# Third layer's attention: output projection moved into the head loop, softmax division after it, weight split moved to GpSimd

## The chip, the cores and the metric

One core of a Trainium2 chip runs the whole program in one launch. The metric is the device time of one execution in microseconds. Five engines work from queues of their own, each strictly in the order of its program: TensorE (PE, its weight loads PEld), VectorE (DVE), ScalarE (ACT), GpSimd (POOL) and SyncE (SP, which issues most DMAs). They meet only at semaphores: an instruction that waits holds up everything behind it on its engine.

## The reference, cut to what matters

Four layers on `x` of 2 x 512 tokens of 256 features. Each layer normalises `x`, computes an attention `s` and a feed-forward `g` from the same normalised `x`, and sets `x = x + s * silu(g)`. The change touches the third layer (`L2` in the names):

```
q = rope(einsum('bim,ghmd->bghid', x, w_aq))      # 16 heads of 128
k = rope(einsum('bim,gmd->bgid', x, w_ak))        # 4 groups, each shared by 4 heads
v = einsum('bim,gmd->bgid', x, w_av)
p = softmax(causal(q k^T * 128**-0.5))
r = einsum('bghij,bgjd,ghdm->bim', p, v, w_ao)    # output projection, summed over heads
E = fp16(gelu(fp16(x) W0^T + bias0)) W1^T + bias1
```

## The kernel before

The third layer's attention, `attention2` in each engine's block, runs over 32 units, a unit being one head of one half of the tokens (512). A unit has four steps, one for each tile of 128 query rows; step `u` is tile `t = u % 4` of unit `u // 4`, with `(t+1)*128` keys. There are 128 steps (`STEPS2`). In step `u` the engines do this.

- PE (`attention2`, L1179 to L1277): `turn(u)` transposes the probabilities of the tile, one 128x128 block at a time (`turn_tile`, L1139), `scores(u + 4)` computes the scores of a later tile (`score_tile`, L1135), a projection follows where the table `EVENT2` has one (`project`, L1190: q or k at L1203 from weights split into two parts, v at L1121), and `values` (`value_tiles`, L1144) follows in a unit's last step. Near the end `output2` (L1242) projects 16 heads at once into 256 features, one tile of tokens at a time: tiles 0 to 3 before the feed-forward, tiles 4 to 7 behind it.
- DVE (L2290): `inverse(u + 2)` takes the reciprocal of the row sums (L2301) and multiplies the probabilities by it (L2303); `maximum(u + 4)` masks the scores in PSUM and takes the row maximum (L2286); `rotate2` applies the rotary embedding to a projected q or k, with three products out of PSUM (L2313, L2316, L2317) and one sum in SBUF (L2319).
- ACT (L1736): `exponent(u + 3)` (L1729), `store_output` of the previous unit in a unit's first step, `store_v` and `store_pt(u)`, which copies the transposed probabilities to SBUF. All copies of ACT have line L1575.
- POOL (L744 to L751) splits the weights of each head's q and each group's k into a high and a low part (L747, L748), and rounds the normalised `x` to fp16 at the end (L750, L751).
- SP (L523) loads the next head's weights when a projection is done, and the weights of the feed-forward when all projections are.

The scores use PSUM banks 0 to 3, the transposes 4 and 5, the values 6, the projections 7 (the first ones 4 to 7). The order of the work is written out by hand: the loops over `u` on PE, DVE and ACT, with the table

```
if w in KV2_UNITS and g + 1 < KV2:  EVENT2[unit * TPB + 1] = ...   # k or v of the next group
if unit + 3 < NH * B:               EVENT2[unit * TPB + 3] = ...   # q, three units ahead
```

Behind the attention DVE splits the two feed-forward weights (`ffn2`, L2545 and L2546), PE runs `ffn2` (L1160 and L1175), ACT the activations, and DVE adds the bias (L2575) and updates `X` in `update`: tiles 0 to 3 from the copy of the projection in `S`, tiles 4 to 7 out of PSUM (L2561, L2563). Then the fourth layer begins on PE with its first projections (L1328, L1323).

Of the kernel before, what the change touches and what calls it, by code (L numbers as in the profile page):

```python
# [21 lines left out]
F16 = mybir.dt.float16  # L22
# [5 lines left out]
B = 2  # L28
# [35 lines left out]
def build(nc, W, out):  # L64
    ctx = ExitStack()
    with ctx:
# [51 lines left out]
        erec = sb("erec", [P, 4])  # L118
        den = sb("den", [P, TPB, GH])
# [141 lines left out]
        h2 = [R1[:, (8 + m) * TOK:(8 + m) * TOK + 256].bitcast(F16) for m in range(8)]  # L261
        gpost2 = [R1[:, (8 + m) * TOK + 256:(8 + m) * TOK + 512] for m in range(NT)]
        OUT_BANK2 = (7, 4, 5, 7, 4, 5, 0, 1)

        x16 = R2[:, 3072:4096].bitcast(F16).rearrange("p (c t) -> p c t", c=DC)
        x16r = rounded("x16r", "R2", 0, [DC, TOK])
        h2r = rounded("h2r", "R1", 0, [8, TOK])[:, :, 0:SEQ]
        WAL, WBL = rounded("wa_low", "W2", 0, [2048]), rounded("wb_low", "W2", 2048, [2048])
        WAH, WBH = rounded("wa_high", "W2", 4096, [2048]), rounded("wb_high", "W2", 6144, [2048])
# [6 lines left out]
        def split_weight(name, inside, first, n):  # L276
# [17 lines left out]
              ("x0", "x1", "identf", "const", "attn0", "ffn0", "ffn0cast", "attn1", "ffn1", "wo23", "ffn2", "ffn3", "stored")}  # L294
# [17 lines left out]
        CORE_A = ("s_ps", "nm", "e_ready", "p_ready", "pt_ps", "pt_sb", "o_ps", "o_used", "pj_ps")  # L312
        corea = [{k: sem(f"{k}_{l + 2}") for k in CORE_A + (() if l == 0 else ("pj_used", "w_parts"))} for l in range(2)]
# [16 lines left out]
        row_max, all_max, tern_cnt, tern_all, fin = (  # L330
            sem(n) for n in ("row_max", "all_max", "tern_cnt", "tern_all", "fin"))
# [74 lines left out]
        EVENT2 = {1: N_FIRST}  # L406
        PJ2.append(("q", 0, 1, 7))
        for unit in range(NH * B):
# [4 lines left out]
            if unit + 3 < NH * B:  # L413
                EVENT2[unit * TPB + 3] = len(PJ2)
                PJ2.append(("q", (unit + 3) % B, (unit + 3) // B, 7))
# [26 lines left out]
        def _(sp):  # L442
# [78 lines left out]
            sp.dma_start(wo23, W["wo2"]).then_inc(ld["wo23"], 16)  # L521
            pj_ps = corea[0]["pj_ps"]
# [15 lines left out]
            sp.dma_start(wa, W["wa2"]).then_inc(ld["ffn2"], 16)  # L538
            sp.dma_start(wb, W["wb2"]).then_inc(ld["ffn2"], 16)
# [13 lines left out]
            sp.dma_start(wa, W["wa3"]).then_inc(ld["ffn3"], 16)  # L553
            sp.dma_start(wb, W["wb3"]).then_inc(ld["ffn3"], 16)
            sp.dma_start(bout, W["bout3"]).then_inc(ld["ffn3"], 16)
            sp.wait_ge(out_ps, NT * 3)
# [16 lines left out]
        def _(pool):  # L573
# [170 lines left out]
            for kind, i in SPLIT2:  # L744
# [4 lines left out]
            pool.wait_ge(ca["s_ps"], NH * TILES)  # L749
            own(pool.tensor_copy(x16, XNT[:, :, :]))  # L750
            pool.tensor_copy(x16r[:, :, :], x16).then_inc(xb_ready, 1)  # L751

# [38 lines left out]
            for k in range(2):  # L791
                pool.wait_ge(row_max, k + 1)
                pool.partition_all_reduce(small[:, 34 + k:35 + k], small[:, 32 + k:33 + k], P,
                                          bass.bass_isa.ReduceOp.max).then_inc(all_max, 1)
            pool.wait_ge(tern_cnt, 4)
            pool.partition_all_reduce(small[:, 44:48], small[:, 40:44], P,
                                      bass.bass_isa.ReduceOp.add).then_inc(tern_all, 1)
            pool.wait_ge(row_max, 3)
            pool.partition_all_reduce(small[:, 57:58], small[:, 56:57], P,
                                      bass.bass_isa.ReduceOp.max).then_inc(all_max, 1)  # L800
# [3 lines left out]
        def _(pe):  # L804
# [343 lines left out]
            def ffn2():  # L1148
# [4 lines left out]
                for b in range(B):  # L1153
                    for m in range(8):
# [3 lines left out]
                        for s in range(2):  # L1158
                            for c in range(DC):
                                ins = mm(PS[m % 2][:, :], wap[s][:, c, m * P:(m + 1) * P],  # L1160
                                         x16r[:, c, b * SEQ:(b + 1) * SEQ], start=s == 0 and c == 0, stop=s == 1 and c == DC - 1)
                        ins.then_inc(f["gu_ps"], 1)
                        if b == 1 and m == 5:
                            ln_transpose(3, (0, 1))
                    pe.wait_ge(s_ready, NT * 2 + TPB)
                    pe.wait_ge(corea[0]["o_used"], NH * B)
# [12 lines left out]
            def attention2():  # L1179
# [33 lines left out]
                def scores(u):  # L1213
                    head, b = u // TILES, u // TPB % B
                    g = head // GROUP
                    pe.wait_ge(qk_ready, max(nth_qk(event_of("q", b, head)), nth_qk(event_of("k", b, g))) + 1)
                    if u >= 4:
                        pe.wait_ge(ca["e_ready"], u - 3)
                    score_tile(u, qs[b], ks2[g % 2][b]).then_inc(ca["s_ps"], 1)

                def turn(u):
                    pe.wait_ge(ca["p_ready"], u + 1)
# [6 lines left out]
                def values(u):  # L1229
                    unit = u // TPB  # L1230
                    b, g = unit % B, unit // B // GROUP
                    pe.wait_ge(ca["pt_sb"], u + 1)
                    pe.wait_ge(v_ready, nth_v(event_of("v", b, g)) + 1)
                    if unit >= 1:
                        pe.wait_ge(ca["o_used"], unit)
                    else:
                        free(2)
                    value_tiles(unit % 2, vv2[g % 2][b]).then_inc(ca["o_ps"], 1)

                def output2(m):  # L1240
# [1536 lines left out]
```

## Time and profile before

| what | us |
|---|---|
| median of three runs | 1247.24 (1245.38 to 1252.27) |
| span of the profiled execution | 1247.1 |
| first turn of the third layer's attention, PE | 477.41 |
| first projection of the fourth layer, PE | 825.35 |

Over the span PE is busy 93%, DVE 59%, ACT 47% and POOL 17%. Line numbers are those of the kernel before. In a timeline row the first number is the start in us from the span's start, the second the duration; brackets hold the idle time of the engine just before and what ended it. A busy PE is modelled from pipelined instructions, so prices of PE are read from starts of neighbouring instructions or from the chain of waits, where each piece ends where the next begins.

### The profile page before, as it was taken

The page shows a single profiled execution, that of the slowest core. Times are in us where ns is not written, and L with a number is a line of the kernel's source. Part 1 is how long each engine was busy: PE and PEld are TensorE (multiplying, and loading weights), DVE is VectorE, ACT ScalarE, POOL GpSimd, SP SyncE. Part 2 cuts the span into 40 slices and gives each one's busy share as a digit, 9 for nine tenths or more (in the row PEclk, how much of TensorE's full clock was granted, in tenths as well). Part 3 has the DMA queues.
Part 4 walks back from the last instruction along what each step waited for, and adds up shares of the span by engine and source line. Part 5 has one row for each costly group of instructions (what it writes and reads, how often), then busy time and mean ns, then how long its engine had stood idle before and what let it go on. Part 6 is the DMA issues. An engine that isn't in the chain of part 4 may idle for free.

```text
span 1247.1 us, 18476 instructions
## 1 busy us (share of the span) xinstructions
PE 1157.1 (93%) x6276; PEld 788.9 (63%) x6276; DVE 732.1 (59%) x2037; ACT 591.5 (47%) x1465; POOL 209.1 (17%) x262
## 2 busy tenths in 40 slices
PE   5989988988999978999999999999999999999999
PEld 4644444523267555666667668877777777776887
DVE  3878726846244378889898853335444444446574
ACT  2735562677822223555555542415555555555140
POOL 3240023521500421010100012010212021110000
PEclk9979999999999998999999999999999999999999
DMA  9001100050222400000000020220000000000001
GB/s 262 5 3 48 49 30 1 18 172 1 101 76 74 169 0 18 14 13 13 13 5 10 9 85 9 80 85 9 26 18 18 17 26 18 18 9 2 0 1 34
DMA packets 26896, 48.66 MB, mean 39 GB/s; under 512 B 3774, under 2 KB 20126, under 8 KB 25734
## 3 DMA queue, kind: packets, MB, share of 16 engines
q1 hardware_dynamic: 24070, 38.13, 9.5%
q0 software_dynamic: 2736, 9.37, 2.6%
q8 instruction: 52, 0.85, 0.3%
q14 instruction: 38, 0.31, 0.1%
HBM read 40.36 MB, written 9.19 MB: 40 GB/s over the span
## 4 chain that ended last, share of the span: by engine, by line
PE 73%; DVE 16%; ACT 6%; issue 4%; POOL 1%; DMA 1%; SPq 0%; ACTq 0%; DVEq 0%; POOLq 0%
PE bank L1144 9%; PE bank L1135 8%; PE bank L1328 8%; PE bank L1139 5%; PE bank L1373 4%; PE bank L1242 4%; PE bank L1323 4%; PE bank L1203 3%; PE bank L1481 2%; PE bank L1037 2%; PE bank L1048 2%; PE bank L1532 2%; PE bank L1499 2%; DVE R L2319 2%; PE bank L957 1%
## 5 line engine op out<-in xcount | busy, mean ns | idle before, releaser
L2286 DVE CUSTOM_DVE_ANT_0 bank<-bank,mask_row 128x128 f32<-128x128 f32 (+3 forms) x256 | 126.8, 496 | 148.4 <-PE bank L1135 147.9
L1575 ACT COPY R<-bank 128x512 f32<-128x512 f32 (+5 forms) x175 | 94.9, 555 | 217.3 <-PE bank L1144 123.5
L1729 ACT ACTIVATE R<-bank,nm 128x128 f32<-128x128 f32 (+3 forms) x256 | 136.3, 532 | 116.4 <-DVE nm L2286 115.2
L1135 PE MATMUL bank<-R 128*128 128x512 f32 (+3 forms) x384 | 135.3, 437 | 0.0
L1139 PE MATMUL bank<-identf,R 128*128 128x128 f32 x640 | 113.0, 276 | 8.4 <-DVE R L2303 8.2
L1575 ACT COPY PT<-bank 128x128 f32<-128x128 f32 (+3 forms) x256 | 108.5, 425 | 24.5 <-PE bank L1139 24.5
L1139 PEld LDWEIGHTS bank<-identf,R 128*128 128x128 f32 x640 | 79.8, 142 | 39.8 <-DVE R L2303 22.3
L1144 PE MATMUL bank<-PT,R 128*128 128x512 f32 (+3 forms) x256 | 74.7, 435 | 5.6 <-ACT PT L1575 5.6
L1144 PEld LDWEIGHTS bank<-PT,R 128*128 128x128 f32 x256 | 47.5, 189 | 34.9 <-issue 15.4
L2188 DVE TENSOR_REDUCE W<-bank 128x1 f32<-128x128 f32 (+3 forms) x128 | 57.0, 485 | 17.8 <-PE bank L913 16.9
L1135 PEld LDWEIGHTS bank<-R 128*128 128x128 f32 x384 | 58.9, 193 | 1.7 <-DVE R L2319 1.1
L2303 DVE TENSOR_SCALAR R<-R,erec 128x128 f32<-128x128 f32 (+3 forms) x128 | 56.4, 441 | 5.2
L1683 ACT ACTIVATE PT<-bank 128x512 f32<-128x512 f32 (+3 forms) x128 | 45.9, 436 | 25.4 <-PE bank L946 25.0
L1373 PE MATMUL bank<-W,R 128*128 128x256 f32 x256 | 55.8, 379 | 0.4 <-ACT R L1575 0.4
L1242 PE MATMUL bank<-W,R 128*128 128x256 f32 x256 | 55.8, 379 | 0.4 <-ACT R L1575 0.4
L2350 DVE TENSOR_SCALAR R<-R,erec 128x128 f32<-128x128 f32 (+3 forms) x128 | 52.8, 413 | 5.1
L1242 PEld LDWEIGHTS bank<-W,R 128*128 128x128 f32 x256 | 48.4, 190 | 7.1 <-issue 0.6
L1373 PEld LDWEIGHTS bank<-W,R 128*128 128x128 f32 x256 | 48.4, 190 | 7.1 <-issue 0.6
L1729 ACT ACTIVATION_READ_ACCUMULATOR R<-bank,nm 128x1 f32 x256 | 50.4, 197 | 0.0
L1037 PE MATMUL bank<-R 96*128 96x512 bf16 x128 | 40.7, 391 | 8.9 <-ACT PT L1696 4.7
L1135 PE MATMUL bank<-W,R 128*128 128x128 f32 (+3 forms) x128 | 45.1, 434 | 0.0
L759 POOL CAST wq_high<-W 128x256 fp32r<-128x256 f32 x15 | 6.0, 397 | 217.3 <-PE bank L1328 217.3
(374 smaller groups left out, 2553.0 us busy)
## 6 DMA issues: line engine op xcount, KB each, us to landing
W<-in_wq SPq DMA_DIRECT2D x32, 128.0 KB, 2.0
W<-in_wo SPq DMA_DIRECT2D x2, 2048.0 KB, 8.2
W<-in_egu SPq DMA_DIRECT2D x1, 2816.0 KB
W<-in_wk SPq DMA_DIRECT2D x20, 128.0 KB, 2.0
R<-xg SPq DMA_DIRECT2D x5, 512.0 KB, 4.5
yg<-R SPq DMA_DIRECT2D x5, 512.0 KB, 3.1
W<-in_wa SPq DMA_DIRECT2D x2, 1024.0 KB, 5.7
W<-in_wb SPq DMA_DIRECT2D x2, 1024.0 KB, 6.9
```

What stands on the lines that cost most here:

```text
L1037: mm(PS[score_bank1(n)][:, :], kstk[0:KQ, g, b * SEQ + j * P:b * SEQ + (j + 1) * P], qstk[0:KQ, g * GH + h, b * SEQ:(b + 1) * SEQ], start= ...
L1135: return mm(PS[u % 4][:, 0:n], q[:, t * P:n], k[:, 0:n], start=True, stop=True)
L1139: ins = tr(PS[4 + u % 2][:, j * P:(j + 1) * P], Pr[u % 4][:, j * P:(j + 1) * P], identf[:, :])
L1144: ins = mm(PS[6][:, j * P:SEQ], v[:, j, :], PT[:, slot, j, j * P:SEQ], start=j == 0, stop=j == TPB - 1)
L1242: ins = mm(PS[OUT_BANK2[m]][:, 0:D], OT23[:, k, m * P:(m + 1) * P], wo23[:, k, :], start=k == 0, stop=k == NH - 1)
L1328: ins = mm(bank[:, :], w[:, c, :], x[:, c, b * SEQ:(b + 1) * SEQ], start=c == 0 and k == 0, stop=c == DC - 1 and k == 2)
L1373: ins = mm(PS[OUT_BANK3[m]][:, 0:D], OT23[:, k, m * P:(m + 1) * P], wo23[:, k, :], start=k == 0, stop=k == NH - 1)
L1575: return nc.scalar.copy(dst, src)
L1729: return fn(Pr[c][:, 0:n], PS[c][:, 0:n], ACT.Exp, scale=-1.0, bias=nm[:, c:c + 1], accum_out=esum[:, c:c + 1])
L2188: dve.tensor_reduce(nmx[b][:, t, h:h + 1], PS[banks[i % len(banks)]][:, 0:(t + 1) * P], AX.X, ALU.max, negate=True).then_inc(smax_used, 1)
L2286: return dve.tensor_tensor_reduce(out=s[:, 0:n], in0=s[:, 0:n], in1=mask_row[:, SEQ - n:SEQ], scale=-1.0, scalar=-MASKED, op0=ALU.add, op1 ...
L2303: ts(p, p, erec[:, c:c + 1], None, ALU.mult).then_inc(ca["p_ready"], 1)
```

## The change

- The probabilities stay undivided. ACT's exponential leaves its row sums in `esum2` (16 columns, four units). DVE takes the reciprocals of a unit's four sums in one instruction (`inverse`), one unit later.
- PE projects each head's output alone: `output(unit, tiles)` multiplies 128 rows of that head (`zt`, two buffers) with that head's 128x256 weights, into one half of bank 3. DVE multiplies it by the reciprocal and adds it to `S` in SBUF (`accumulate`). Scores have three banks instead of four and run three steps ahead.
- On PE a unit's values are computed in steps 0 and 1 of the next unit, its output in step 3 of the next and step 2 of the one after. q is projected in step 1, two units ahead; k or v in step 3.
- On DVE the rotation of q is cut: three products in step 2, the sum in step 3.
- `output2` and the copies and products that belonged to it are gone. `update` takes all eight tiles from `S`. The last unit's output stands inside `ffn2` on PE.
- SP loads the feed-forward weights before the attention (to `R1`). POOL splits them (`split_ffn2`) after the first two weight splits, and rounds `x` (`round_x16`) after the fourth.

The diff, cut to the core (buffers, names of semaphores and the fourth layer's renumbered waits are left out):

```diff
-            if w in KV2_UNITS and g + 1 < KV2:
-                EVENT2[unit * TPB + 1] = len(PJ2)
+            if unit + 2 < UNITS2:
+                EVENT2[unit * TPB + 1] = len(PJ2)
+                PJ2.append(("q", (unit + 2) % B, (unit + 2) // B, 7))
+            if w in KV2_UNITS and g + 1 < KV2:
+                EVENT2[unit * TPB + 3] = len(PJ2)
...
 SP
+            sp.wait_ge(ffn[1]["y_ps"], NT)
+            sp.dma_start(wa2, W["wa2"]).then_inc(ld["ffn23"], 16)
+            sp.dma_start(wb2, W["wb2"]).then_inc(ld["ffn23"], 16)
...
 POOL
+            def split_ffn2():
+                pool.wait_ge(ld["ffn23"], 32)
+                pool.wait_ge(ffn[1]["xup"], NT)
+                for src, high, low in ((wa2, WAH, WAL), (wb2, WBH, WBL)):
+                    own(pool.tensor_copy(high[:, :], src))
+                    own(pool.tensor_tensor(low[:, :], src, plain(high[:, :]), ALU.subtract))
...
 PE
                 def turn(u):
-                    pe.wait_ge(ca["p_ready"], u + 1)
+                    pe.wait_ge(ca["e_ready"], u + 1)
...
+                def output(unit, tiles):
+                    pe.wait_ge(ca["z_ready"], unit + 1)
+                    for t in tiles:
+                        k = unit * TPB + t
+                        if k >= 2:
+                            pe.wait_ge(ca["acc"], k - t % 2)
+                        mm(OUT_HALF2[t % 2], zt[unit % 2][:, t * P:(t + 1) * P], wo23[:, unit // B, :],
+                           start=True, stop=True).then_inc(ca["out2_ps"], 1)
...
                 for u in range(STEPS2):
+                    unit, v = u // TPB, u % TPB
                     turn(u)
-                    if u + 4 < STEPS2:
-                        scores(u + 4)
+                    if u + 3 < STEPS2:
+                        scores(u + 3)
+                    if v == 0 and unit >= 1:
+                        values(unit - 1, (0, 1))
+                    elif v == 1 and unit >= 1:
+                        values(unit - 1, (2, 3))
+                    elif v == 2 and unit >= 2:
+                        output(unit - 2, (2, 3))
+                    elif v == 3 and unit >= 1:
+                        output(unit - 1, (0, 1))
                     if u in EVENT2:
                         project(EVENT2[u])
-                    if u == STEPS2 - 3:
-                        output2(0)
-                    if u % TPB == TPB - 1:
-                        values(u)
-                for m in range(1, TPB):
-                    output2(m)
-                ffn2()
-                for m in range(TPB, NT):
-                    output2(m)
+                values(UNITS2 - 1, range(TPB))
+                output(UNITS2 - 2, (2, 3))
+                ffn2({1: lambda: output(UNITS2 - 1, (0, 1)), 3: lambda: output(UNITS2 - 1, (2, 3))})
...
 DVE
+                def inverse(unit):
+                    c = slice(unit % 4 * TPB, unit % 4 * TPB + TPB)
+                    dve.wait_ge(ca["e_ready"], unit * TPB + TPB)
+                    dve.reciprocal(erec2[:, c], esum2[:, c]).then_inc(ca["inv"], 1)
+
+                def accumulate(unit, tiles):
+                    b, head = unit % B, unit // B
+                    dve.wait_ge(ca["inv"], unit + 1)
+                    for t in tiles:
+                        k = unit * TPB + t
+                        dve.wait_ge(ca["out2_ps"], k + 2 - t % 2)
...
+                            ins = stt(out=dst, in0=OUT_HALF2[t % 2], scalar=r, in1=dst, op0=ALU.mult, op1=ALU.add)
+                        ins.then_inc(ca["acc"], 1)
...
                 for u in range(STEPS2):
-                    if u + 2 < STEPS2:
-                        inverse(u + 2)
-                    if u + 4 < STEPS2:
-                        maximum(u + 4)
-                    if u in EVENT2:
-                        rotate2(EVENT2[u])
+                    unit, v = u // TPB, u % TPB
+                    if v == 0 and unit >= 2:
+                        accumulate(unit - 2, (0, 1))
+                    elif v == 3 and unit >= 2:
+                        accumulate(unit - 2, (2, 3))
+                    if u + 3 < STEPS2:
+                        maximum(u + 3)
+                    if v == 0 and u - 1 in EVENT2:
+                        rotate_all(EVENT2[u - 1])
+                    elif v == 1 and unit >= 1:
+                        inverse(unit - 1)
+                    elif v == 2 and u - 1 in EVENT2:
+                        rotation = rotate2(EVENT2[u - 1])
+                        next(rotation)
+                        next(rotation)
+                    elif v == 3 and u - 2 in EVENT2:
+                        for _ in rotation:
+                            pass
+                accumulate(UNITS2 - 2, (0, 1))
+                inverse(UNITS2 - 1)
+                accumulate(UNITS2 - 2, (2, 3))
+                accumulate(UNITS2 - 1, range(TPB))
```

`next(rotation)` runs `rotate2` up to its next `yield`: the first call issues one product out of PSUM, the second the other two, and the loop in step 3 issues the sum.

## Rows read from the trace of the kernel before

**Rows 1.** Engines by stretch: us, busy (count) of each engine, PEclk, DMA share, GB/s
```profile
477.00:745.00 268.00, 251.15 (x1172) 174.64 (x1173) 221.50 (x650) 139.48 (x418) 25.58 (x34) 0.99 0.05 18
745.00:765.00 20.00, 20.00 (x95) 17.62 (x93) 7.03 (x4) 2.59 (x6) 8.19 (x6) 1.00 0.14 40
765.00:798.00 33.00, 31.87 (x202) 27.62 (x202) 16.68 (x45) 19.00 (x29) 1.63 (x2) 1.00 0.00 0
798.00:826.00 28.00, 28.00 (x131) 24.61 (x130) 3.15 (x8) 1.90 (x3) 0.00 (x0) 1.00 0.24 90
471.00:481.00 10.00, 6.59 (x31) 5.32 (x30) 8.47 (x27) 4.17 (x15) 1.60 (x2) 0.75 0.08 25
```

**Rows 2.** Waits, 478 to 733 us: who for whom, us in total, times, longest
```profile
PEld bank L1139 <- DVE R L2303: 18.7, 34, 1.1
```

**Rows 3.** The chain that ended last: start, us, what
```profile
594.09 0.86 PE bank L1135 x2
594.95 1.37 PE bank L1203 x6
596.32 2.16 PE bank L1144 x8
...
599.46 1.78 PE bank L1121 x16
...
602.22 0.44 PE bank L1139 x4
...
744.47 20.72 PE bank L1242 x96
```

**Rows 4.** Timeline of PE: first value product of four units
```profile
553.39 2.32 PE L1144 MATMUL bank<-PT,W 128*128 128x512 f32 x8
...
580.54 2.42 PE L1144 MATMUL bank<-PT,W 128*128 128x512 f32 x8 [1.18 <-ACT PT L1575]
587.59 0.59 PE L1144 MATMUL bank<-PT,W 128*128 128x512 f32 x1
...
619.85 1.34 PE L1144 MATMUL bank<-PT,R 128*128 128x512 f32 x3
```

**Rows 5.** Timeline of DVE: a row maximum, a rotation, a product-sum out of PSUM
```profile
442.26 0.48 DVE L2523 SCALAR_TENSOR_TENSOR R<-bank,sgate,PT 128x256 f32<-128x256 f32 x1 [0.81 <-PE bank L1541]
442.66 0.42 DVE L2506 TENSOR_TENSOR R<-R 128x256 f32<-128x256 f32 x1
...
600.43 0.43 DVE L2286 CUSTOM_DVE_ANT_0 bank<-bank,mask_row 128x256 f32<-128x256 f32 x1
...
604.94 0.69 DVE L2313 TENSOR_TENSOR W<-bank,W 128x512 f32<-128x512 f32 x1 [0.62 <-PE bank L1203]
...
607.07 0.69 DVE L2319 TENSOR_TENSOR R<-W 128x512 f32<-128x512 f32 x1
```

**Rows 6.** Timeline: a unit's values on PE and the ACT copy that waits for them
```profile
604.74 2.32 PE L1144 MATMUL bank<-PT,W 128*128 128x512 f32 x8
...
607.09 0.59 ACT L1575 COPY R<-bank 128x512 f32<-128x512 f32 x1 [1.97 <-PE bank L1144]
```

**Rows 7.** Timeline: the first exponential and the first turn
```profile
475.50 0.37 ACT L1729 ACTIVATE R<-bank,nm 128x128 f32<-128x128 f32 x1 [12.44 <-DVE nm L2286]
...
477.41 0.48 PE L1139 MATMUL bank<-identf,R 128*128 128x128 f32 x1 [3.41 <-DVE R L2303]
```

**Rows 8.** Timeline: a subtraction on POOL and the rotation's sum on DVE beside it
```profile
462.98 2.35 POOL L743 TENSOR_TENSOR x_low<-XNT,x_high 128x1024 fp32r<-128x1024 f32 x1
...
463.18 2.69 DVE L2319 TENSOR_TENSOR R<-R 128x512 f32<-128x512 f32 x1
```

**Rows 9.** Timeline: the third layer's last update and the fourth layer's first projection
```profile
825.35 0.58 PE L1328 MATMUL bank<-x_low,wq_first_high 128*128 128x512 f32 x1
...
825.81 0.42 DVE L2561 TENSOR_TENSOR R<-R,bank 128x256 f32<-128x256 f32 x1 [6.03 <-PE bank L1242]
...
826.72 1.41 DVE L1989 BATCH_NORM_STATS2 stat<-X 128x6 f32<-128x256 f32 x4
```

More of the change, by code:

```diff
@@ L1146, in value_tiles, with ffn2 @@
                 return ins
-            def ffn2():
+            def ffn2(between):
                 f = ffn[2]
@@ L1160, in ffn2 @@
                                 ins = mm(PS[m % 2][:, :], wap[s][:, c, m * P:(m + 1) * P],
[L1161 removed]
+                                         x16r[:, b, c, :], start=s == 0 and c == 0, stop=s == 1 and c == DC - 1)
                         ins.then_inc(f["gu_ps"], 1)
+                        if b == 0 and m in between:
+                            between[m]()
                         if b == 1 and m == 5:
                             ln_transpose(3, (0, 1))
[L1165 to L1166 removed]
                     for t in range(TPB):
@@ L1227, in turn, with values @@
                     turn_tile(u).then_inc(ca["pt_ps"], 1)
-                def values(u):
-                    unit = u // TPB
+                def values(unit, blocks):
                     b, g = unit % B, unit // B // GROUP
[L1232 to L1240, printed above, removed]
-                    for k in range(NH):
-                        ins = mm(PS[OUT_BANK2[m]][:, 0:D], OT23[:, k, m * P:(m + 1) * P], wo23[:, k, :],
-                                 start=k == 0, stop=k == NH - 1)
-                    ins.then_inc(out_ps, 1)
+                    if blocks[0] == 0:
+                        pe.wait_ge(v_ready, nth_v(event_of("v", b, g)) + 1)
+                        if unit >= 1:
+                            pe.wait_ge(ca["z_ready"], unit)
+                        else:
+                            free(2)
+                    for j in blocks:
+                        pe.wait_ge(ca["pt_sb"], unit * TPB + TPB)
+                        ins = mm(PS[6][:, j * P:SEQ], vv2[g % 2][b][:, j, :], PT[:, unit % 2, j, j * P:SEQ],
+                                 start=j == 0, stop=j == TPB - 1)
+                    if blocks[-1] == TPB - 1:
+                        ins.then_inc(ca["o_ps"], 1)
+                def output(unit, tiles):
[6 more added lines that the diff above has]
+                           start=True, stop=True).then_inc(ca["out2_ps"], 1)
                 pe.wait_ge(xnt_ready, LN_PAIRS * 2 + 2)
@@ L1758, in store_output @@
                 def store_output(unit):
-                    head, b = unit // B, unit % B
                     act.wait_ge(ca["o_ps"], unit + 1)
-                    copy(OT23[:, head, b * SEQ:(b + 1) * SEQ], PS[6][:, :]).then_inc(ca["o_used"], 1)
+                    if unit >= 2:
+                        act.wait_ge(ca["out2_ps"], (unit - 1) * TPB)
+                    copy(zt[unit % 2], PS[6][:, :]).then_inc(ca["z_ready"], 1)
                 store_v(2)
                 ln_copy(2, (2, 3))
-                for u in range(3):
+                for u in range(2):
                     exponent(u)
@@ L2322, in attention2, with rotate_all @@
-                rotate2(1)
-                rotate2(3)
-                rotate2(4)
-                for u in range(4):
+                def rotate_all(e, between=None):
+                    if PJ2[e][0] != "v":
+                        for n, _ in enumerate(rotate2(e)):
+                            if n == 0 and between:
+                                between()
+                rotate_all(0, lambda: ln_scale(2, 1))
+                rotate_all(1)
+                rotate_all(3)
+                rotate_all(4)
```

177 lines of the change are left out of this document (88 added, 89 removed).

## The prediction

> **What bounds the kernel now.** I read the stages first, by the busy time of each engine [rows 1]. From the third layer's first turn (477.41 us [rows 7]) to the fourth layer's first projection (825.35 [rows 9]) are 347.9 us, and PE is the engine to look at in all of them: 251 of 268 us in the head loop, 20 of 20 and 28 of 28 in the two halves of the output projection, 31.9 of 33 in the feed-forward. A busy PE is not PE at its limit, so I next read the chain of waits for prices without idle time [rows 3]: a transpose costs 0.44 / 4 = 0.11 us, a score tile of 512 keys 0.86 and shorter ones in proportion (2.16 for a unit's four), a unit's values 2.16, a projection of q or k 1.40, of v 1.78, and one output product of 256 features 20.72 / 48 = 0.43. A unit without k or v therefore needs 10 x 0.11 + 2.16 + 2.16 + 1.40 = 6.8 us. Last I read how long units take [rows 4]: eight of them, with two k and two v, 619.85 - 553.39 = 66.5 us, against 8 x 6.8 + 2.8 + 3.6 = 60.8 of work; and a unit that waits for nobody 587.59 - 580.54 = 7.05, so 0.25 goes at the seams between instructions. The rest is PE waiting, and the waits name the divided probabilities (18.7 us in total [rows 2]). That is all that a perfect overlap could give back.
>
> **The change, part by part.** *PE's work stays.* The 128 output products of 0.43 us are as many as before: 60 more of them stand ahead of the feed-forward, four inside it, and none disappears. So the time changes by the change in PE's idle time alone, and I count that over the 347.9 us. Work, in the order of the changed loop: unit 0 without values 4.6, unit 1 with a k and its first two outputs 9.1, 28 units of 6.8 + 1.73 with 5 k and 6 v 256.3, the last two units, without q and the last three scores, 12.9, the last values and outputs 3.0, the feed-forward 33.0 [rows 1] with the last four outputs 1.7: 320.6, of which a score of 0.9 lay before the first turn. 347.9 - 319.7 = 28.2 us were idle, seams and a slow clock.
>
> *The division* (a reciprocal and a product in each step) leaves the path from the exponential to the turn. The wait of [rows 2] goes. What is late next is the place where DVE's new work meets PE's new work.
>
> *The new wait.* In a unit's step 3 PE issues `output(unit - 1, (0, 1))`, which waits until DVE has added tiles 2 and 3 of unit - 2. PE projected those in step 2, so DVE can't have them earlier, and its queue has more in front of them. I walk both queues from the end of step 2's score tile (256 keys), at which PE and DVE part:
> - PE: two outputs 0.86, turn of four blocks 0.44, scores of 384 keys 0.65, then the wait: 1.95 us.
> - DVE: it sees the score 0.19 after PE has issued it (604.74 + 2.16 = 606.90, and the copy starts at 607.09 [rows 6]); row maximum 0.43; three products of the rotation 607.07 - 604.94 = 2.13; two product-sums out of PSUM, the second 0.40 behind the first and 0.48 long, 0.88 [rows 5]; PE restarts some 0.05 later: 3.68 us.
>
> PE waits 3.68 - 1.95 = 1.7 us, once a unit, in units 2 to 29 (the first have nothing to add, the last no rotation): 28 x 1.7 = 47.6 us. Queued behind it on PE are the projection of k or v and the next unit's turn, scores and values. DVE can't use this time: it stands at the maximum of step 2 until PE's scores of that step come, and the rotation, whose projection was ready since step 1, stands behind that maximum. So the loop is a ring with no slack: PE's next 6.6 us of work, then DVE's 3.7. A unit takes 6.8 + 1.73 + 1.7 = 10.2 us, or 10.4 with seams, against 8.3 on average before. The bounds: if maximum and product-sums cost only what they hold up the queue (0.36 and 0.38) the wait is 1.4; with DVE's second semaphore waits and PE's weight load showing, 2.1. Over 28 units 39 to 59; I take 47.6, the rows as they stand.
>
> *Smaller terms.* After a k the next q needs bank 7, which DVE frees after a maximum of 512 keys (about 0.7, an estimate from the 0.43 of 256) and three products: 0.19 + 0.7 + 2.13 + 0.05 since that score, against PE's values, a turn of two blocks and a score of 128 keys, 2.16 + 0.22 + 0.22 = 2.6. That makes 0.45 six times, 2.6 us. Seams: 0.2 a unit in the 28, 5.6 (0 to 7). Units 0 and 1: 1.0. The clock: granted 0.75 from 471 to 481 and 0.99 over the loop, after 3.4 us without PE work [rows 1, 7]; the gap at the start stays, and so does 1% of 268 = 2.6.
>
> *Start.* The first turn no longer waits for a division: the exponential of 475.50 takes 0.37 and its sum some 0.1, so it starts at 476.0 and not 477.41 [rows 7], 1.4 earlier. Against that, POOL's split of the feed-forward weights begins when the second weight split is done, just at the last first rotation. The sum of a rotation took 2.69 us beside a POOL subtraction and takes 0.69 alone [rows 5, 8]: 2.0 later (0 to 4). Net +0.6. The Trainium skill, page "SBUF — State Buffer", section "SBUF: two separate sides", says that a DVE instruction with two SBUF inputs and a GpSimd instruction exclude each other for the whole instruction; by that the sum could wait out a POOL subtraction of 2048 columns, some 4.7 us as an estimate from twice the row, and the total would be about 3 us more. The 2.69 against 0.69 of the trace agrees with that rule; the ring above is made of products out of PSUM and would not change by it.
>
> *Hidden.* POOL's four long instructions, some 14 us by twice the price of [rows 8] and casts about half as long, lie in the first two units, before q of head 2 needs POOL; without that cover PE would wait for the weight split, up to 10 us once. The feed-forward's weights are asked for before PE's first projection of the layer, and SP's new wait in front of them is for work that ends before the next thing it waits for. ACT has two fewer things to do per tile at the end and is idle almost half the loop [rows 1]. DVE's own split (7.0 us) lay under the output projection [rows 1] and costs nothing either way.
>
> *Transition.* Before, the second half of the output projection (27.6 us) hid the last bias, activation and updates; only the last tile's product came after it, at 825.81, and the statistics at 826.72 [rows 9]. Now PE stands in front of layer 4 right behind the feed-forward: 0.7 until the last bias is added, and DVE does four updates (twice 0.42 each) and the statistics (1.41, and some 0.4 to gather them) before it can copy k out of a bank that PE's fourth projection needs: 2.0 more (0 to 3).
>
> *Sum.* 320.6 + 47.6 + 2.6 + 5.6 + 1.0 + 2.6 + 0.6 + 0.7 + 2.0 = 383.3, against 347.9: 35.4 us more. Nothing behind 825.35 changes in its work. The profiled execution has a span of 1247.1, the median of the runs is 1247.24, the same within 0.1; the forecast is 1282. Its own range, from the bounds, is 1268 to 1298.
>
> **The rivals.** *No new wait: PE fills up.* If DVE comes to the product-sums in time, the division's wait is gone and nothing replaces it: 1282 - 47.6 = 1234, faster by 1.1%. It speaks for it that DVE has less to do in a unit (about 2 of maxima, 2.8 of rotation, 1.8 of product-sums, 7 in all) than PE (8.5), so nothing forces the wait but the order. Against it is the order itself: the rotation stands between step 2's maximum and the product-sums. It decides where the wait per unit falls below 0.45 us: 35.4 / 28 = 1.26 less than I count. Chance 0.13.
>
> *Half hidden.* DVE runs ahead in some units, the wait is 0.5 to 1.0: 1252 to 1262, and at its lower end no difference. Chance 0.06, of which 0.03 for no difference.
>
> *The clock falls.* PE fell to 1.2 GHz where it had stood 3.4 us [rows 1, 7], and kept 2.4 in a loop that already idles 0.9 us a unit. With 1.7 to 2.1 in 10.2 us it could fall in places. A fall at the start cost 2.6; one in each eight units is 4 x 2.6 = 10, so 1292, one in every unit 28 x 2.6 = 73, so 1355. Chance 0.07, mostly of the small one.
>
> *The change doesn't do what it says.* PE's products need their own order anyway, and the diff removes the division from PE's path without doubt; what could fail is only the claim that ACT's row sums are in time for DVE, a unit later, which they are by 4 us. No chance of its own.
>
> **How the numbers follow.** The forecast has 0.74, the rivals 0.13, 0.06 and 0.07. A measurement of this kernel can tell about 0.5%, 6.2 us, from no change. Slower by more: 0.74 + 0.03 + 0.07 = 0.84; no difference 0.03; faster 0.13. The range goes from 1252, which leaves out the rival that fills PE, to 1302, which takes in the forecast's upper bound and a clock that falls a few times.
>
> **What would show it.** In the profile after: units of 10.2 to 10.6 us without k or v, eight of them 89 to 92; PE's idle time in front of the output products ended by DVE's product-sum into `S`, 1.4 to 2.1 each, 28 times; DVE idle in front of the second tile's maximum; no PE wait for DVE in front of the turns; the feed-forward starting near 824 and layer 4 near 861. I am wrong if the outputs start without waiting, if the unit is under 9 us, or if POOL's splits stop PE.

## The result and the profile after

The changed kernel takes 1283.63 us (median of 4 runs, 1283.0 to 1288.66) and the kernel before, beside it, 1246.57 (1245.38 to 1252.27): a ratio of 1.0298 with a 95% interval of 1.0268 to 1.0328, slower. Run again, unaltered, it came to 1283.65 (five runs), ratio 1.0283 [1.0259, 1.0308]. The profiled execution after took 1283.48 us, with a span of 1281.5.

The waits of the third layer's head loop (478 to 820 us), who for whom, us in total, times, longest:

```profile
DVE bank L2333 <- PE bank L1242: 116.9, 68, 4.0
...
PE bank L1275 <- DVE R L2357: 41.1, 26, 1.6
...
PE bank L1242 <- DVE R L2372: 3.7, 1, 3.7
...
PE bank L1275 <- DVE R L2354: 3.2, 2, 1.6
```

The wait of the turns for the division [rows 2] is not among them. In its place PE's output products (L1275) wait for VectorE's product-sums (L2357, in head 0 L2354): 28 times, 44.3 us together, 1.58 each. VectorE in turn stands idle 117 us in front of its maxima (L2333), because PE's scores are late. Two engines that wait for each other in turn are a ring, and the timeline of PE in one step 2 and 3 shows where it closes:

```profile
638.14 0.60 PE L1242 MATMUL bank<-W,R 128*128 128x256 f32 x2
638.58 1.03 PE L1275 MATMUL bank<-W,R 128*128 128x256 f32 x4
639.44 0.60 PE L1161 MATMUL bank<-identf,R 128*128 128x128 f32 x4
639.88 0.81 PE L1242 MATMUL bank<-W,R 128*128 128x384 f32 x2
642.27 1.10 PE L1275 MATMUL bank<-W,R 128*128 128x256 f32 x4 [1.58 <-DVE R L2357]
```

and beside it VectorE (timeline of all engines, its lines alone):

```profile
638.78 0.43 DVE L2333 CUSTOM_DVE_ANT_0 bank<-bank,mask_row 128x256 f32<-128x256 f32 x1 [2.41 <-PE bank L1242]
...
639.12 0.69 DVE L2366 TENSOR_TENSOR R<-bank,W 128x512 f32<-128x512 f32 x1
...
639.83 0.69 DVE L2368 TENSOR_TENSOR R<-bank,W 64x512 f32<-64x512 f32 x1
...
640.53 0.68 DVE L2369 TENSOR_TENSOR R<-bank,W 64x512 f32<-64x512 f32 x1
641.25 0.88 DVE L2357 SCALAR_TENSOR_TENSOR R<-bank,erec,R 128x256 f32<-128x256 f32 x2
```

From the point where PE is done with issuing step 2's score (638.58; VectorE starts on it at 638.78) VectorE needs 3.69 us until PE can go on (642.27); PE has work for 2.11 of them. VectorE stood idle 2.41 us before that score came, and the three products of the rotation, which need nothing of that score, stand behind its maximum.

What a unit takes is read from the first value products (timeline of PE; units 555.86 to 576.56 have neither k nor v, and eight units end at 666.66):

```profile
555.86 1.67 PE L1263 MATMUL bank<-PT,R 128*128 128x512 f32 x4
...
566.21 1.67 PE L1263 MATMUL bank<-PT,R 128*128 128x512 f32 x4
...
576.56 1.67 PE L1263 MATMUL bank<-PT,W 128*128 128x512 f32 x4
...
666.66 0.59 PE L1263 MATMUL bank<-PT,R 128*128 128x512 f32 x1
```

A plain unit takes 10.35 us and eight units 90.1, of which 8 x 1.58 are the wait. The engines from 520 to 700 us (busy time and count of PE, weight loads, VectorE, ScalarE, GpSimd; granted clock, DMA share, GB/s):

```profile
520.00:700.00 180.00, 153.90 (x729) 111.14 (x728) 112.34 (x288) 76.45 (x212) 11.78 (x21) 1.00 0.03 10
```

PE is busy 153.9 of 180 us, 85%, where before it was 251 of 268, 94% [rows 1]; the clock is full. The start of the layer, on PE, GpSimd and VectorE:

```profile
475.69 0.45 PE L1161 MATMUL bank<-identf,R 128*128 128x128 f32 x1 [3.38 <-ACT R L1776]
...
483.24 4.50 POOL L756 TENSOR_TENSOR wb_low<-R,wb_high 128x2048 fp32r<-128x2048 f32 x1
...
483.86 4.42 DVE L2372 TENSOR_TENSOR R<-R 128x512 f32<-128x512 f32 x1
...
488.34 0.49 PE L1242 MATMUL bank<-R 128*128 128x128 f32 x2 [3.67 <-DVE R L2372]
```

The first turn comes 1.7 us earlier than before [rows 7], but a rotation's sum beside a subtraction of GpSimd takes 4.42 us, and PE's next score waits 3.67 us for it. So engines can hold each other up here without a semaphore between them. The end of the layer, on PE and VectorE:

```profile
824.58 0.82 PE L1182 MATMUL bank<-x16r,wa_high 128*128 128x512 f32 x2
...
859.86 0.50 PE L1359 MATMUL bank<-x_low,wq_first_high 128*128 128x512 f32 x1 [0.52 <-DVE PT L2637]
...
864.75 0.66 DVE L2430 COPY R<-bank 128x512 f32<-128x512 f32 x1
...
865.55 0.35 PE L1354 MATMUL bank<-wv_first_high,x_low 128*128 128x256 f32 x1 [1.25 <-DVE R L2430]
```

Layer 4 starts at 859.86 and not at 825.35 [rows 9]: 34.5 us later. Before it PE waits 0.52 us for the last bias, and behind it 1.25 for the copy of k, both new.

### The profile page after: what moved, and what is told of

Same layout as the page of the kernel before. It is cut to its first block and busy times, and to the rows that moved or that the text cites. A ratio compares the mean times of both kernels' runs of the same rounds, so it can differ in the third digit from the quotient of the medians.

```text
span 1281.5 us, 18616 instructions
## 1 busy us (share of the span) xinstructions
PE 1156.5 (90%) x6272; PEld 785.4 (61%) x6276; DVE 720.3 (56%) x1937; ACT 600.1 (47%) x1461; POOL 213.6 (17%) x266
## 5 line engine op out<-in xcount | busy, mean ns | idle before, releaser
L2333 DVE CUSTOM_DVE_ANT_0 bank<-bank,mask_row 128x128 f32<-128x128 f32 (+3 forms) x128 | 63.3, 496 | 117.7 <-PE bank L1242 116.9
L1275 PE MATMUL bank<-W,R 128*128 128x256 f32 x256 | 68.0, 388 | 45.0 <-DVE R L2357 41.8
L1161 PEld LDWEIGHTS bank<-identf,R 128*128 128x128 f32 x640 | 83.0, 141 | 34.0 <-issue 13.7
L1157 PE MATMUL bank<-R 128*128 128x128 f32 (+3 forms) x256 | 89.7, 434 | 0.0
L1275 PEld LDWEIGHTS bank<-W,R 128*128 128x128 f32 x256 | 46.0, 189 | 67.4 <-issue 62.2
L2357 DVE SCALAR_TENSOR_TENSOR R<-bank,erec,R 128x256 f32<-128x256 f32 x120 | 52.6, 479 | 18.6 <-issue 16.0
L1404 PE MATMUL bank<-W,R 128*128 128x256 f32 x256 | 55.8, 379 | 0.4 <-ACT R L1605 0.4
L2423 DVE TENSOR_SCALAR R<-R,erec 128x128 f32<-128x128 f32 (+3 forms) x128 | 52.8, 412 | 5.1
L773 POOL CAST wq_high<-W 128x256 fp32r<-128x256 f32 x15 | 6.4, 427 | 274.0 <-DMA W<-in_wq 274.0
L1242 PE MATMUL bank<-R 128*128 128x128 f32 (+3 forms) x128 | 46.1, 445 | 3.7 <-DVE R L2372 3.7
L781 POOL CAST wq_high<-W 128x256 fp32r<-128x256 f32 x15 | 5.9, 396 | 215.6 <-PE bank L1359 215.6
## 6 DMA issues: line engine op xcount, KB each, us to landing
W<-in_wo SPq DMA_DIRECT2D x2, 2048.0 KB, 10.4
```

The lines of the kernel that those rows point to most:

```text
L1157: return mm(PS[u % 4][:, 0:n], q[:, t * P:n], k[:, 0:n], start=True, stop=True)
L1161: ins = tr(PS[4 + u % 2][:, j * P:(j + 1) * P], Pr[u % 4][:, j * P:(j + 1) * P], identf[:, :])
L1242: mm(PS[u % 3][:, 0:n], qs[b][:, t * P:n], ks2[g % 2][b][:, 0:n], start=True, stop=True)\
L1275: mm(OUT_HALF2[t % 2], zt[unit % 2][:, t * P:(t + 1) * P], wo23[:, unit // B, :], start=True, stop=True).then_inc(ca["out2_ps"], 1)
L1404: ins = mm(PS[OUT_BANK3[m]][:, 0:D], OT23[:, k, m * P:(m + 1) * P], wo23[:, k, :], start=k == 0, stop=k == NH - 1)
L2333: dve.tensor_tensor_reduce(out=x[:, 0:n], in0=x[:, 0:n], in1=mask_row[:, SEQ - n:SEQ], scale=-1.0, scalar=-MASKED, op0=ALU.add, op1=ALU.mi ...
```

## The experiments

The theory to test: the 44 us are the price of an order on one engine, three products that stand between a score and the product-sums. Against it stood: VectorE simply has too much work; PE's own order; the clock. Ratios are to the kernel before, run beside each.

**One more product in step 2.** A VectorE product that nobody reads, put into the stretch itself.

```
 elif v == 2 and u - 1 in EVENT2:
+    tt(scratch, rope2[:, 0, :], rope2[:, 1, :], ALU.mult)
     rotation = rotate2(EVENT2[u - 1])
```

> One more VectorE product of 512 columns, whose result nobody reads, stands in step 2 between the maximum and the rotation, 30 times. Theory (VectorE's queue from step 2's score to the product-sums sets the unit): every microsecond put there shows in full. Each product of the rotation holds the queue some 0.7 us, so 28 x 0.69 = 19 us: near 1303, and PE's wait in front of the step-3 outputs grows from 1.58 to about 2.3 each. Rival (VectorE is idle half of the unit, so that the wait has another cause): 1284, wait unchanged. Rival (PE's clock falls with the longer pause): over 1310, with a granted clock well below 0.98.

Measured 1320.47 us, ratio 1.0584 [1.0549, 1.0618]: 37 us more than the changed kernel, twice the 19 of the theory. Timeline of PE, waits from 478 to 860 us, engines from 520 to 700 us:

```profile
582.14 1.10 PE L1275 MATMUL bank<-W,R 128*128 128x256 f32 x4 [2.19 <-DVE R L2357]
```
```profile
PE bank L1275 <- DVE R L2357: 57.5, 27, 2.2
```
```profile
520.00:700.00 180.00, 148.54 (x664) 106.15 (x665) 109.27 (x274) 68.82 (x192) 12.86 (x20) 0.95 0.03 9
```

The plain unit takes 10.95 us, 0.60 more: the additional product holds VectorE's queue about that long (578.39 to 579.00). That makes 28 x 0.60 = 17. Most of the other 20 go with the clock: the granted clock, in the third place from the end of the row, is 0.95 here and 1.00 in the kernel after. Two plain units of this run, one behind the other (engines, from wait to wait):

```profile
780.37:791.33 10.96, 8.77 (x40) 6.19 (x41) 6.98 (x19) 4.65 (x13) 1.12 (x2) 1.00 0.05 13
791.33:803.98 12.65, 10.46 (x41) 6.86 (x41) 7.00 (x19) 4.65 (x13) 0.00 (x0) 0.87 0.00 0
```

Both have the same wait of 2.19 us and the same work; in the second PE's part of it takes 1.69 us longer, at a granted clock of 0.87. Eight of the 27 units between the first and the last of these waits are like that (0.86 to 0.88), 13.4 us together; in the other 19 the clock is 1.00. The remaining 5 of the 35 us between the two profiles lie ahead of these units and in layer 4. So the theory of the ring and the rival of the clock both hold, the second only from here on; why the clock fell in one unit and not in the next is not shown.

**The same product in step 1**, behind the reciprocal (`inverse(unit - 1)`).

> The same additional product, but in step 1 behind the reciprocal, where VectorE then stands still until step 2's score comes. Theory (only the stretch between step 2's score and the product-sums counts): hidden, 1284 within 2 us. Rival (VectorE's total work in a unit is what bounds): 28 x 0.69 = 19 us, 1303 as for the product in step 2.

Measured 1286.39 us, ratio 1.0304 [1.0272, 1.0336], no difference from the changed kernel that these runs can tell: the median lies 2.8 us higher, a little outside the expected 2, and inside the range of the changed kernel's runs. Plain units take 10.35 us again, and the wait is the same (waits, 478 to 860 us):

```profile
PE bank L1275 <- DVE R L2357: 41.9, 27, 1.6
```

VectorE's amount of work is not the bound: 0.7 us in one place costs 0.6 a unit, and in another nothing. This profile also shows the start in another form (timeline of GpSimd, of VectorE):

```profile
475.23 4.50 POOL L756 TENSOR_TENSOR wa_low<-R,wa_high 128x2048 fp32r<-128x2048 f32 x1
```
```profile
475.44 4.83 DVE L2372 TENSOR_TENSOR R<-W 128x512 f32<-128x512 f32 x1
```

Here GpSimd doesn't wait for k's first weights (3.12 us in the profile after), so the first of GpSimd's two subtractions met the last sum ahead of the loop; the first turn then waits 5.44 us instead of 3.38, and unit 1 follows unit 0 without a stall. The additional product is not the reason: the unaltered kernel, run again, shows the same form, with a first turn at 480.08 us behind a wait of 5.45.

**The rotation ahead of the maximum.** The same instructions, the three products of step 2 first.

```
+if v == 2 and u - 1 in EVENT2:
+    rotation = rotate2(EVENT2[u - 1])
+    next(rotation)
+    next(rotation)
 if u + 3 < STEPS2:
     maximum(u + 3)
...
-elif v == 2 and u - 1 in EVENT2:
-    rotation = rotate2(EVENT2[u - 1])
-    next(rotation)
-    next(rotation)
```

> The three products of the rotation in step 2 are issued ahead of step 2's maximum and no longer behind it; the same instructions, the projection that they read is ready since step 1. Theory (they stand between the score and the product-sums): VectorE's path shrinks by the part of the 2.1 us that fits into its idle time; step 2's maximum then comes later itself, since only about 1.4 us are idle there. By a walk through both queues the wait falls from 1.58 to about 0.9 each and the time to about 1262 (-21). Rival (the maximum, not the rotation, is what the next steps hang on, so the exponential and the turn of step 3 come late instead): no change or slower, 1284 to 1300.

Measured 1263.45 us, ratio 1.0119 [1.0091, 1.0148]: 20 us back. Waits from 478 to 820 us:

```profile
PE bank L1275 <- DVE R L2357: 21.5, 27, 0.8
```

The wait falls from 1.58 to 0.8 and the plain unit to 9.57 us. The other half stays, because the three products are longer than the time that VectorE has to spare: they can start only when PE has done the projection of step 1. In one step 2 (timeline of VectorE) PE has issued the score by 568.59, and the maximum follows at 570.05:

```profile
568.03 0.69 DVE L2366 TENSOR_TENSOR R<-bank,W 128x512 f32<-128x512 f32 x1 [1.66 <-PE bank L1225]
...
570.05 0.41 DVE L2333 CUSTOM_DVE_ANT_0 bank<-bank,mask_row 128x256 f32<-128x256 f32 x1
```

**The projection of k and v ahead of the outputs**, on PE.

```
+if u in EVENT2:
+    project(EVENT2[u])
-elif v == 3 and unit >= 1:
+if v == 3 and unit >= 1:
     output(unit - 1, (0, 1))
-if u in EVENT2:
-    project(EVENT2[u])
```

> On PE the projection of k or v in step 3 goes ahead of the two outputs that wait. Theory (PE stands still behind that wait while other work of 1.4 to 1.8 us is ready): in the 11 units that have a k or v the wait is covered, up to 1.6 each, but the outputs and all behind them come later for VectorE: about -9, 1275. Rival (the projection itself waits for its bank or its weights there): no change, 1284.

Measured 1276.44 us, ratio 1.0222 [1.0189, 1.0255], 7 us less than the changed kernel. Only the units without k or v still wait (waits, 478 to 860 us):

```profile
PE bank L1275 <- DVE R L2357: 26.0, 17, 1.6
```

That PE stands behind the wait with other work in its queue is therefore part of the price, but a small one: 17 waits of the 28 have nothing to put in front, and of the 17 us of the eleven others some 7 return as longer waits of the projections for their bank (9.2 us in this run's profile, 1.8 in the one after).

**Two products ahead of the maximum**, the third between step 3's product-sums and step 3's maximum.

```
     tt(u[0:hf, :], x[hf:, :], rope2[hf:, 1, :], ALU.mult)
+    yield
     tt(u[hf:, :], x[0:hf, :], rope2[0:hf, 1, :], ALU.mult).then_inc(rope_mul, 1)
...
+if v == 2 and u - 1 in EVENT2:
+    rotation = rotate2(EVENT2[u - 1])
+    next(rotation)
+    next(rotation)
+if v == 3 and u - 2 in EVENT2:
+    next(rotation)
 if u + 3 < STEPS2:
     maximum(u + 3)
...
-elif v == 2 and u - 1 in EVENT2:
-    rotation = rotate2(EVENT2[u - 1])
-    next(rotation)
-    next(rotation)
```

> Of the rotation in step 2 two products are issued ahead of step 2's maximum, the third between step 3's product-sums and step 3's maximum. Theory (two products just fill VectorE's idle time before step 2's score; with none left between that score and the product-sums, VectorE's path is 0.19 + 0.43 + 0.88 + 0.05 = 1.55 us against PE's 1.95): the wait in front of the step-3 outputs vanishes, 44 us go, and some of it returns as later maxima: about 1242. Rival (half of what the rotation gave back in front of the maximum is all there is, since step 3's maximum and the turn behind it come late): 1262, as with all three products ahead of the maximum.

Measured 1241.77 us (1235.32 to 1246.36), ratio 0.996 [0.9942, 0.9978]: 42 us less than the changed kernel, against waits of 44, with the same instructions on both engines. VectorE in one step 2 and 3 (timeline of VectorE):

```profile
633.11 0.69 DVE L2366 TENSOR_TENSOR R<-bank,W 128x512 f32<-128x512 f32 x1 [1.66 <-PE bank L1225]
633.82 0.69 DVE L2368 TENSOR_TENSOR R<-bank,W 64x512 f32<-64x512 f32 x1
634.52 0.43 DVE L2333 CUSTOM_DVE_ANT_0 bank<-bank,mask_row 128x256 f32<-128x256 f32 x1
634.87 0.14 DVE L2333 DVE_READ_ACCUMULATOR2_ANT nm<- 128x1 f32 x1
634.87 0.87 DVE L2357 SCALAR_TENSOR_TENSOR R<-bank,erec,R 128x256 f32<-128x256 f32 x2
635.78 0.68 DVE L2370 TENSOR_TENSOR R<-bank,W 64x512 f32<-64x512 f32 x1
```

The maximum no longer waits for its score, since the two products more than fill the time before it, and the product-sums follow it at once. They don't just fit, as the expectation had it: PE had issued the score by 633.67, which VectorE can see 0.20 later, so the products keep the maximum 0.65 us too long, and the path from 633.67 to the end of the product-sums (635.74) takes 2.07 us and not 1.55. PE's next two outputs (timeline of PE) start 2.22 us behind that point without a wait, so it is only just enough:

```profile
633.67 1.03 PE L1275 MATMUL bank<-W,R 128*128 128x256 f32 x4
...
635.89 1.10 PE L1275 MATMUL bank<-W,R 128*128 128x256 f32 x4
```

PE's first value products stand 637.80 - 628.92 = 8.88 us apart, against 8.53 of counted work; PE waits once for a product-sum, 0.7 us, at the loop's end. This settles the cause of the 44 us: the order of VectorE's queue, and neither its load nor PE's.

The six runs lie 11 us apart, and the profile is of the fastest (1235.32). In it PE does not stall at the start: the sum of the first q in the loop met only the end of GpSimd's subtraction (timelines of GpSimd and of VectorE).

```profile
478.60 4.52 POOL L756 TENSOR_TENSOR wb_low<-R,wb_high 128x2048 fp32r<-128x2048 f32 x1
...
481.78 1.90 DVE L2373 TENSOR_TENSOR R<-R 128x512 f32<-128x512 f32 x1
```

Whether that is what sets the six runs apart is not shown.

**GpSimd's split in pieces** of 512 columns, one behind each later weight split.

```
-own(pool.tensor_copy(high[:, :], src))
-own(pool.tensor_tensor(low[:, :], src, plain(high[:, :]), ALU.subtract))
+for n in range(4):
+    x = slice(512 * n, 512 * n + 512)
+    own(pool.tensor_copy(high[:, x], src[:, x]))
+    own(pool.tensor_tensor(low[:, x], src[:, x], plain(high[:, x]), ALU.subtract))
+    yield
...
-    split_ffn2()
+    pieces = split_ffn2()
+if n_split >= 2:
+    next(pieces, None)
```

> GpSimd's split of the feed-forward weights is cut into eight pieces of 512 columns, one behind each later weight split, instead of four instructions of 2048 columns at the start of the layer. Theory (a sum of VectorE with two SBUF inputs stands still until GpSimd's whole subtraction is over, 4.42 us for 0.69 in the profile after): the stall at the start shrinks to at most one short subtraction, 3.7 us back, 1280. Rival (the two only share the port, the stall is a matter of bytes and comes back in small portions at each later piece): 1284. Rival (the pieces come in the way of the weight splits or of the feed-forward's start): slower than 1284.

Measured 1280.34 us, ratio 1.0262 [1.0247, 1.0277]. No sum stands still for long any more: the last of the first ones takes 1.15 us and ends 0.55 behind the cast of the first piece (473.22, 0.61 us long), which comes ahead of that piece's subtraction; and that of the first q in the loop, which took 4.42, takes 0.69 (timeline of GpSimd with the first piece, and of VectorE):

```profile
473.91 1.59 POOL L758 TENSOR_TENSOR wa_low<-R,wa_high 128x512 fp32r<-128x512 f32 x1
```
```profile
473.23 1.15 DVE L2377 TENSOR_TENSOR R<-W 128x512 f32<-128x512 f32 x1
...
483.34 0.69 DVE L2377 TENSOR_TENSOR R<-R 128x512 f32<-128x512 f32 x1
```

The median is 3.3 us below both medians of the changed kernel, as the stall would have it. To settle so small a step the changed kernel was run again:

> The changed kernel once more, unaltered, beside the same runs of the kernel before: 1283.6, ratio 1.0298, as measured. The split in pieces came to 1280.3 (1.0262 [1.0247, 1.0277]); if the stall at the start is real, the two intervals part here; if not, this run lies at 1280 to 1282.

Its runs (1281.81 to 1288.39) lie above all five of the split in pieces (1279.78 to 1281.53), but the two intervals of the ratios still overlap. The stall itself is shown by the profiles: from the first value product of unit 0 to that of unit 1 PE takes 10.12 us here (482.26 to 492.38) and 15.43 in the profile after (482.79 to 498.22), where 3.67 are the wait and the granted clock from 480 to 500 us was 0.94 and then 0.89, against 1.00 here. Layer 4 starts at 854.01, 5.9 us earlier, but half of that is lost again there, where the clock from 860 to 880 us is 0.83 and was 1.00. That the stall is worth 3.3 us of the total is likely and not more.

**All three together**: this order, a k's three products ahead of step 0's maximum, and the split in pieces.

> The order of the run before (two products ahead of step 2's maximum, the third behind the product-sums), a k's three products ahead of step 0's maximum too, and GpSimd's split in pieces. Theory: the terms add, 1242 - 2 (the wait for the bank after a k) - 4 (the split) = 1236, some 0.8% below the kernel before. Rival (what one part frees the other takes up): 1242, no difference from the kernel before that can be told.

Measured 1236.51 us (1232.88 to 1238.26), ratio 0.9907 [0.989, 0.9925]: 0.9% below the kernel before, the fastest version here that computes the right result; its interval lies below that of the two products ahead of the maximum alone. What the second and the third part bring each was not measured on top of the new order. PE is busy 177.94 of 180 us of the loop (engines from 520 to 700 us), against 153.90 in the changed kernel:

```profile
520.00:700.00 180.00, 177.94 (x858) 129.53 (x857) 129.90 (x333) 84.49 (x248) 22.91 (x32) 1.00 0.03 10
```

**The kernel before without its division.** What was the removed wait worth?

```
 def turn(u):
-    pe.wait_ge(ca["p_ready"], u + 1)
+    pe.wait_ge(ca["e_ready"], u + 1)
...
-def inverse(u):
...
-inverse(0)
-inverse(1)
...
-    if u + 2 < STEPS2:
-        inverse(u + 2)
```

> The kernel before, with the division left out: no reciprocal, no product of the probabilities with it, the turn waits for the exponential alone; the output of the third layer's attention is not normalised. It measures what the removed wait was worth by itself. Theory (18.7 us of waits end at the division, but the score of the next step and ACT's copies come late behind them, so only a part comes back): about 1241, 6 us less. Rival (the whole wait comes back): 1229. Rival (the waits lie beside others): 1247.

Measured 1236.02 us, ratio 0.9908 [0.9891, 0.9925]: 11.4 us less. That is 0.6 of the 18.7 in the wait's row [rows 2], twice what was expected. The version above with all three parts stands at the same time: taken as a whole, the change brings nothing beyond the division that these runs show. PE has the same work in both.

**Half a product in step 2.**

```
+tt(scratch[:, 0:256], rope2[:, 0, 0:256], rope2[:, 1, 0:256], ALU.mult)
```

> As the kernel with one product more in step 2, with half of that product's columns (256). The whole product lengthened PE's wait from 1.58 to 2.13 us and the unit from 10.35 to 10.95, which makes some 17 us of the 37; in the rest the granted clock of the head loop stood at 0.95 and not at 1.00. Theory (the clock falls only where the wait is near 2.1 us): half the product adds some 0.3 to 0.4 us to 28 units, about 10 us, 1294, with the loop's clock at 1.00. Rival (the clock falls with any longer wait): above 1300, with the loop's clock below 0.98. Rival (the additional product itself, not the wait, costs twice): 1302.

Measured 1308.76 us, ratio 1.0485 [1.0462, 1.0508]: 25 more, and the theory, 10, falls. Timeline of PE and engines from 520 to 700 us:

```profile
567.79 1.10 PE L1275 MATMUL bank<-W,R 128*128 128x256 f32 x4 [1.92 <-DVE R L2357]
...
569.70 1.67 PE L1263 MATMUL bank<-PT,R 128*128 128x512 f32 x4
...
578.47 1.10 PE L1275 MATMUL bank<-W,R 128*128 128x256 f32 x4 [1.92 <-DVE R L2357]
...
580.38 1.67 PE L1263 MATMUL bank<-PT,W 128*128 128x512 f32 x4
```
```profile
520.00:700.00 180.00, 150.45 (x689) 107.82 (x688) 110.97 (x287) 72.06 (x200) 10.81 (x19) 0.97 0.03 9
```

Undisturbed units take 580.38 - 569.70 = 10.68 us, 0.33 more, as the half product should; 28 of them make 9. The rest goes with the clock: 0.97 and not 1.00 already at waits of 1.92 us. From wait to wait, seven units and no others have a granted clock of 0.86 to 0.89, and they are 1.7 us longer than their kind, 11.8 together; with the 9 that is about the whole difference of the two spans (1302.5 and 1281.5). This profile is of the fastest of the four runs; the 4 us to their median are not accounted for. The rival that the product costs twice by itself is out, since the undisturbed units show its single price.

## Why the prediction came out, and where its steps were off

- **The ring** was the forecast's main term and is what happened: 28 waits, 1.58 us each and 44.3 in all, against 1.7 and 47.6. VectorE's path of 3.68 us measured 3.69, but the close sum hides two misses that cancel: the maximum holds the queue 0.34 us (638.78 to 639.12) and not 0.43, and PE starts 0.14 behind the last product-sum (642.13 to 642.27) and not 0.05. On PE's side there are 2.11 and not 1.95 us of work before the wait. Its outputs and its turn take the 0.86 and 0.44 that were counted; its score stands in the row with 0.81 and not 0.65, a busy time whose end is modelled, so how much of this 0.16 is real stays open. One more product in the stretch lengthens the unit by its length, in step 1 it costs nothing, and taking the products out of it gives 42 us back.
- **The unit** of 10.2 to 10.4 (eight 89 to 92) is 10.35 (90.1), and a q behind a k costs 10.82 - 10.35 = 0.47 (498.22 to 509.04), not 0.45. A small misreading: the row of a projection of q says 1.37 us where the sum takes 1.40 [rows 3], about 1 us over the layer.
- **The start was under-sized.** The step that took 2.0 us for a sum beside GpSimd's subtraction, from the 2.69 us of a shorter one, measured 4.42 - 0.69 = 3.7, near the far end of its own bounds, and the clock that fell behind it cost more. The stalls tell why: the sum of 483.86 ends at 488.28 and GpSimd's subtraction beside it at 487.74; in the run with a product in step 1 they end at 480.27 and 479.73. Both times the sum ends 0.54 us behind its neighbour, and the one that took only 1.90 us (481.78) ends 0.56 behind its own (483.12). So the price is what is left of the neighbour that the sum meets. The Trainium skill, page "SBUF — State Buffer", section "SBUF: two separate sides", says that the one of the two that starts first holds the shared ports for its whole instruction; the traces agree, and the 4.7 us that the prediction worked out by it were nearer than its own 2.0. Of the places that a sum can be hit the prediction named one, the last rotation ahead of the loop; in the profile after it was the first one inside.
- **The transition was over-sized:** 0.52 and 1.25 us against 0.7 and 2.0. It was not tested by itself.
- **The sum.** The stretch that the prediction added up to 383.3 us is 859.86 - 477.41 = 382.4 in the profile after. That it is so close is in part luck: the ring was 3.3 us too dear and the transition 0.9, and the start some 3 too cheap (1.7 earlier and 5.3 for the stall and its clock, 3.6 and not 0.6). The base of 1247.1 is a span and 1247.24 a device time; in the runs on record a span is some 2 us shorter than its time, so these two are not the same quantity. It changes nothing in the 35.4 us more.
- **The division** was only said to leave the path. By itself it was worth 11.4 us, which the forecast never needed, since it counted PE's idle time anew. Read the other way the account is -11.4 + 44.3 + 3.3 + 1.8 = 38, against 1283.63 - 1246.57 = 37.1 measured; it is rough, as the 3.3 is only likely and the 6 x 0.47 behind a k are not in it.
- **The rivals.** "PE fills up", 1234, is what the kernel becomes when the order is mended: 1241.8 with two products moved and 1236.5 with all three parts. What the prediction said against it, the order itself, was the point that decided. "Half hidden" has a slip: a wait of 0.5 is 1282 - 28 x 1.2 = 1248, not 1252. "The clock falls" did not happen in the units of this loop, at 1.00 from 520 us to its end, but it was near: the forecast's upper bound for the wait, 2.1 us, is what the whole additional product made of it (2.19), and there the total was 1320, beyond the 1298 that the bound was given as. A bound on a wait of PE has to carry the clock with it, as a case with its own price.

## What to carry to other kernels

When a dependent step moves onto another engine's in-order queue, walk both queues from the event at which they part, and list what the other engine has queued ahead of the answer that doesn't need that event: it is moved ahead of the event, as much of it as leaves that engine's path to the answer shorter than the work that the first engine still has. Here that was two products, though they took 0.65 us more than the idle time; three were too many. Total load of the engine did not decide; 0.7 us cost nothing in one step and 0.6 per unit in the next, and the same instructions in another order made 42 us of difference. Long GpSimd instructions with VectorE sums of two SBUF operands beside them are worth cutting into pieces: the sum that took 4.42 us in the head loop took 0.69 then, and that this is worth 3.3 us of the total is likely.

## What was not expected of the hardware

With PE waits of 1.58 us in units of 10.35 the granted clock stayed at 1.00 (2.4 GHz) from 520 us to the end of the loop; with waits of 1.92 it was 0.97 and with 2.19 it was 0.95 (520 to 700 us), a mixture of full and half clock (1.2 GHz). In the whole loop it fell in seven and in eight units, each of which took 1.7 us more, while the units between them ran at 1.00. The half product's 9 us of waiting cost 25, the whole one's 17 cost 37.
